# First-half sources issued by two queues, and the turning of a tile's lots two slots later

**Profile.** How to read it: one execution, slowest core, us unless ns; L and a number is a source line. 1 busy time by engine, 2 the same in 40 slices (tenths; PEclk the granted TensorE clock), 3 DMA queues, 4 the chain that set the end, 5 groups by cost and what they waited for, 6 DMA issues and landing times.

```text
span 422.9 us, 9446 instructions
## 1 busy us (share of the span) xinstructions
PE 407.8 (96%) x4072; PEld 381.8 (90%) x4072; DVE 191.8 (45%) x264; ACT 143.2 (34%) x191; POOL 256.4 (61%) x232
## 2 busy tenths in 40 slices
PE   3999999998999999999999999999999999999987
PEld 1675898898999999999999999999989999999977
DVE  1397671562437433580447351761467251735000
ACT  2554155304432343332432443233424242202222
POOL 5777787777778777887778777877787000000000
PEclk9987999999999999999999999999999999999999
DMA  7952532461265314461255216451355015420000
GB/s 237 376 218 62 163 98 34 106 182 36 35 169 143 94 23 134 109 176 15 56 144 158 76 23 162 111 145 21 87 118 166 3 17 171 127 55 2 2 2 0
DMA packets 36224, 42.85 MB, mean 101 GB/s; under 512 B 23294, under 2 KB 27109, under 8 KB 36054
## 3 DMA queue, kind: packets, MB, share of 16 engines
q1 hardware_dynamic: 28246, 38.95, 32.2%
q0 software_dynamic: 7296, 1.88, 4.6%
q10 hardware_dynamic: 640, 1.42, 1.0%
HBM read 13.62 MB, written 0.00 MB: 32 GB/s over the span
## 4 chain that ended last, share of the span: by engine, by line
PE 70%; POOL 18%; issue 6%; DMA 2%; SPq 2%; ACT 1%; DVE 1%; POOLq 0%
PE h1t_ps L714 37%; POOL rows_sb L337 18%; PE top_ps L759 14%; PE gram_ps L749 7%; PE work_ps L813 3%; PE top_ps L776 3%; PE work_ps L832 2%; SPq L252 2%; PE top_ps L769 1%; PE top_ps L768 1%; DMA source_sb<-x_sb 1%; PE top_ps L783 1%; DVE prods L570 1%; DMA rows_sb<-tbl,ids_sb 1%; DMA ids_sb<-ids 1%
## 5 line engine op out<-in xcount | busy, mean ns | idle before, releaser
L337 POOL DMA_INDIRECT rows_sb<-tbl,ids_sb x228 | 256.2, 1124 | 71.9 <-issue 69.2
L714 PE MATMUL h1t_ps<-w_sb,prods 117*128 117x128 f32 x1736 | 212.0, 277 | 0.2
L714 PEld LDWEIGHTS h1t_ps<-w_sb,prods 117*128 117x128 f32 x1736 | 200.8, 191 | 5.7 <-issue 3.1
L570 DVE TENSOR_TENSOR prods<-source_sb,x_sb 117x512 f32<-117x512 f32 x64 | 59.9, 954 | 77.9 <-DMA source_sb<-x_sb 43.0
L759 PE MATMUL top_ps<-gram,w_sb 128*128 128x128 f32 x624 | 71.1, 275 | 1.4 <-ACT gram L370 1.4
L759 PEld LDWEIGHTS top_ps<-gram,w_sb 128*128 128x128 f32 x624 | 70.3, 192 | 1.5 <-ACT gram L370 1.5
L570 DVE TENSOR_TENSOR prods<-source_sb 117x1024 f32<-117x1024 f32 x64 | 58.2, 950 | 0.0
L370 ACT ACTIVATE gram<-gram_ps 128x1280 f32<-128x1280 f32 x32 | 39.6, 1238 | 52.6 <-PE gram_ps L749 52.6
L359 ACT ACTIVATE h1t_sb<-h1t_ps 128x512 f32<-128x512 f32 x31 | 18.5, 597 | 92.7 <-PE h1t_ps L714 86.7
L749 PE MATMUL gram_ps<-spread,h1t_sb 32*128 32x80 f32 x1024 | 36.3, 278 | 1.4 <-ACT h1t_sb L359 1.4
L392 ACT ACTIVATE thrice_sb<-rows_sb 128x1584 f32<-128x1584 f32 (+1 forms) x16 | 29.3, 1832 | 21.6 <-DMA rows_sb<-tbl,ids_sb 19.4
(11 more groups left out here) (73 smaller groups left out, 241.3 us busy)
## 6 DMA issues: line engine op xcount, KB each, us to landing
source_sb<-x_sb SPq DMA_DIRECT2D x154, 156.0 KB
rows_sb<-tbl,ids_sb POOLq DMA_INDIRECT x228
hot_near<-hot_ids SPq DMA_DIRECT2D x6, 512.0 KB, 5.1
w_sb<-w SPq DMA_DIRECT2D x1, 2496.0 KB, 18.7
apart_sb<-thrice_sb SPq DMA_DIRECT2D x112, 19.5 KB
source_sb<-x_sb SPq DMA_DIRECT2D x22, 78.0 KB
prods<-hot_ids SPq DMA_DIRECT2D x2, 640.0 KB, 8.1
prods<-hot_ids SPq DMA_DIRECT2D x2, 512.0 KB, 10.1
```

Source lines behind the costliest of these rows:

```text
L337: pool.indirect_dma_start(rows_sb[t % 2][:, f, :], None, tables[f], bass.IndirectOffsetOnAxis(ap=ids_sb[:, t, f:f + 1], axis=0))\
L570: dve.tensor_tensor(to[0:ROWS, k:k + many, :], part[0:ROWS, low:low + many, :], one.to_broadcast([ROWS, many, CHUNK]), ALU.mult).then_inc( ...
L714: last = pe.matmul(h1t_ps[n % 2][:, g, :], at, w0_sb[0:rows_of(k), k, :], start=(k == 0), stop=(k == NP - 1))
```

**Timings so far.**

- time, median of 3 runs: 432.02 us (428.97 to 436.87)
- the profiled execution's time: 424.68 us
- its span: 422.9 us
- PE (TensorE matmul) busy: 407.8 us, 96%
- VectorE busy: 191.8 us, 45%
- ScalarE busy: 143.2 us, 34%
- GpSimd busy: 256.4 us, 61%
- DMA queue that SyncE and ScalarE feed most (q1), share of 16 engines: 32.2%
- GB/s, mean: 101

**Reference program.**

```python
e = jnp.stack([tbl_f[ids[:, f]] for f in range(39)], axis=1)   # batch 1024, 39 fields, 16 wide
x0 = h = e
for W in (W0, W1):                                             # 128 outputs each
    h = jnp.einsum('bfd,bqd,hfq->bhd', x0, h, W.reshape(Hout, 39, Hk))
    outs.append(h)
z = jnp.sum(jnp.concatenate(outs, axis=1), axis=2)             # 1024 x 256
h = jnp.concatenate([z, dense_ctx], axis=1)
h = jnp.maximum(h @ W_top1 + b_top1, 0.0)                      # 512
h = jnp.maximum(h @ W_top2 + b_top2, 0.0)                      # 256
y = h @ W_top3
```

**Change tried.** Two things. The four lots of tile t + 1 were turned in the slots (c, slot) = (1, 1), (1, 2), (1, 3), (2, 0) of tile t and are turned in (1, 3), (2, 0), (2, 1), (2, 2), for the tiles from 2 on. And for these tiles the DMAs of the first half's sources 3 and 4 (5 of 11) are issued by ScalarE, behind its copy of the first layer's result in chunk 2; the other 6 stay on SyncE. The second half's sources stay as they were.

```diff
--- before.py
+++ after.py
@@ -236,7 +236,17 @@
 
         def lot_slot(t, c, slot):
 
-            return {(1, 1): 0, (1, 2): 1, (1, 3): 2, (2, 0): 3}.get((c, slot)) if 1 <= t < TILES - 1 else None
+            return {(1, 3): 0, (2, 0): 1, (2, 1): 2, (2, 2): 3}.get((c, slot)) if 1 <= t < TILES - 1 else None
+
+        def by_act(t, h, j):
+
+            return t >= HOT_EARLY and h == 0 and j >= SOURCES - 1
+
+        def source_rows(t, h, j, g):
+
+            shift = (SHIFTS[g][j] if j < SOURCES else LAST[g])
+            half = slice(COLS // 2 * h, COLS // 2 * (h + 1))
+            return source_sb[F * g:F * (g + 1), h, j - 1, :], x_sb[t % 2][READ[shift]:READ[shift] + F, half]
 
         @block.sync
         def _(sp):
@@ -247,11 +257,9 @@
                              hot_ids[t:t + 1, 0:STEADY * BT].to_broadcast([128, STEADY * BT]))\
                   .then_inc(hot_ids_loaded[t % 2], 16)
 
-            def bring_source(t, h, j, g, shift):
-                half = COLS // 2
-                sp.dma_start(source_sb[F * g:F * (g + 1), h, j - 1, :],
-                             x_sb[t % 2][READ[shift]:READ[shift] + F, half * h:half * (h + 1)])\
-                  .then_inc(source_loaded[h][0 if j == 1 else 1 if j < SOURCES else 2], 16)
+            def bring_source(t, h, j, g):
+                to, of = source_rows(t, h, j, g)
+                sp.dma_start(to, of).then_inc(source_loaded[h][0 if j == 1 else 1 if j < SOURCES else 2], 16)
 
             def bring_second(t, j, g, shift):
 
@@ -275,9 +283,11 @@
                     sp.wait_ge(multiplied, STEPS * (CHUNKS * (t - 1) + 2 * h + 2))
                 for j in range(1, SOURCES):
                     for g in range(3):
-                        bring_source(t, h, j, g, SHIFTS[g][j])
+                        if not by_act(t, h, j):
+                            bring_source(t, h, j, g)
                 for g in range(2):
-                    bring_source(t, h, SOURCES, g, LAST[g])
+                    if not by_act(t, h, SOURCES):
+                        bring_source(t, h, SOURCES, g)
 
             def bring_apart(t, h):
 
@@ -410,6 +420,16 @@
                 to = x_sb[t % 2][:, :].rearrange("p (b d) -> p b d", d=D)[:, :, LOT * lot:LOT * (lot + 1)]
                 act.activation(to, bank[0:ROWS, :].rearrange("p (d b) -> p b d", d=LOT), ACT.Copy)\
                    .then_inc(turned_copied, 1)
+
+            def bring_shares(t):
+
+                act.wait_ge(turned_copied, LOTS * (t + 1))
+                act.wait_ge(multiplied, STEPS * (CHUNKS * (t - 1) + 2))
+                for j in range(1, SOURCES + 1):
+                    for g in range(3 if j < SOURCES else 2):
+                        if by_act(t, 0, j):
+                            to, of = source_rows(t, 0, j, g)
+                            act.dma_start(to, of).then_inc(source_loaded[0][1 if j < SOURCES else 2], 16)
 
             def copy_z1(t):
                 act.wait_ge(gram_copied, CHUNKS * (t + 1))
@@ -517,6 +537,8 @@
                     if lots[slot] is not None:
                         copy_lot(t + 1, lots[slot], work_ps[:, :])
                 copy_h1t(n)
+                if c == 2 and HOT_EARLY <= t + 1 < TILES:
+                    bring_shares(t + 1)
                 if n == 1:
                     triple_part(1, False)
                 if n == 2:
```

**Outcome.** The kernel now needs 10.5% more time.

The changed kernel takes 474.75 us (median of 4 runs, 471.37 to 480.72), the kernel before 430.5 us in the same comparison. The ratio is 1.1052, 95% interval 1.0998 to 1.1106: slower by some 44 us, where 8.5 us had been forecast. Ratios here are taken from the fast runs alone and medians from all runs, so the two need not agree to the last digit.

The account below looks back on a forecast made before the run. TensorE was taken as the bound, about 46.6 us a tile, with no slack at the hand-over. A stall of 1.6 us in six tiles, 9.6 us, less the 1.10 us gather wait, gave +8.5 us: 439 us, range 430 to 446.

Parts of the forecast that it names:

- Transfers start later: Source transfers before each hand-over: the last turn moves some 4.5 to 5 us later, so SyncE starts near 258.5.
- the hand-over had next to no slack: Where TensorE's next tile begins: the last product ends at 268.27, wanted at about 268.5, 0.2 us of slack.
- The share gives back 2.4 us: First-half source issues: five of eleven move to ScalarE, SyncE's six take 4.9 us, giving back 2.4 us.
- the stall of 1.6 us a tile: TensorE at each hand-over: the last product ends 2 us later against 0.2 us of slack, an estimated 1.6 us.
- The stall is paid once: TensorE at six hand-overs: the sum counts 1.6 us of stall in each tile, 9.6 us, and nothing behind it.
- The gathers' 1.1 us: The turn at 105.02: it no longer waits 1.10 us for its gathers.
- The strongest way to the other side: Source landing: two queues cover the shift and the later turn hides late gathers; then it ends at about 428 us.

**Why the prediction was wrong.**

The direction was right, and the size far off: +8.5 us was forecast, with a chance of 0.52 on a change within 2%, and about +44 us came. The main cause of the outcome is the later turning of the lots, which starts the source transfers too late, and the clock that TensorE loses in the wait: with this shift alone, and all issues left on SyncE, the kernel took 475.33 us, 1.099 times the kernel before; with the second queue alone it took 1.017 times.

**Transfers start later: right.** The forecast put their start 4.5 to 5 us later. In the trace SyncE's first issue lay 13.3 us ahead of TensorE's need and lies 9.1 us ahead of it now, 4.2 us less. That the hand-over had next to no slack was right as well: TensorE's first layer idled for 0.2 us in the whole kernel before, and in the six hand-overs for 19.6 us after.

**The share gives back 2.4 us: wrong.** This step took the pace of the issues, 0.8 us each, for the limit, and let two queues halve the count. From SyncE's first issue to the multiply of the third source it took 10.85 us before and 11.34 us after (means of the six tiles, 10.7 to 11.3 and 10.8 to 12.0), and 11.1 us with the shift alone and one queue: nothing came back. The limit is the bytes. Over such a stretch both kernels moved the same 163 GB/s, with a DMA share of 0.60 before and 0.63 after (windows of 10.8 and 11.7 us), and in its fullest 3 us 203 and 213 GB/s. By an estimate from the trace of the kernel before, one queue alone asks for as much: 156 KB in each 0.744 us is 215 GB/s. With the transfers cut to half their bytes, and the number of issues and of packets kept, the last tile's time fell from 10.77 to 6.55 us and the kernel, in one run, to 437.28 us. The Trainium skill, "DMA: Bandwidth & Descriptors", section "Issuing engines are not separate DMA queues", says just this: DMAs from any engine run on the same 16 DMA engines and interleave, and issuing from several engines saves only the time of the issuing. The traces agree. In numbers: eleven issues ended 7.0 us after the first, before 8.9 us, and the data was no earlier. So the stall of 1.6 us a tile became 3.3 us (19.6 us in six tiles, 2.6 to 3.8 each).

**The stall is paid once: wrong.** The sum had idle time only, and this is the largest term that it lacked. After each wait TensorE ran for 7 to 10 us at a granted clock of 0.50, the lower of its two levels, where the kernel before had 1.00 through all its middle tiles. Over the six tiles the same matmuls kept TensorE busy for 304.45 us, before 278.21 us: 26.2 us more, 4.4 us a tile. With 4.2 us of unread matmuls put into each wait the clock stayed at 1.00 and the kernel took 457.17 us for 474.75, though TensorE had 25 us more to do. The Trainium skill, "TensorE: Matmul & The Clock Gate", section "HAM oscillation — how this bites in real kernels", describes a loop whose DMA wait comes in every round and lets the clock fall in every round; the rows here agree, six times in one kernel.

**The gathers' 1.1 us: right and small.** The first turned lot of tile 2 waited 1.10 us and waits no longer.

**The sum itself had slips.** A start 4.7 us later with 2.4 us given back is 2.3 us, and less 0.2 us of slack 2.1 us of stall, not 1.6 us. By the forecast's own terms (the last issue at 263.4, the multiply 3.5 us behind it) the multiply of the third source comes at 266.9 and not at 266.6, and the total would have been +11.5 us. And 8.5 us on top of the 432.02 us that the kernel before had taken is 440.5 us, not 439 us. None of this explains the miss.

With what the traces show, the terms are 6 x (3.3 + 4.4) - 1.1 = 45 us, which is the 44.65 us measured over these tiles, told as a sum. The held ScalarE, 6.0 to 6.8 us a tile, was not in the sum at all. With early lots, where the sources are there in time, VectorE's compare behind the squares of the held ScalarE comes last, and the trace puts the idle time of the share there (the share costs about 7 us in all); no run with early lots takes this wait out, so that the whole 7 us are its work is not shown. With late lots it is hidden behind the late source, since putting ScalarE's squares ahead of its issues left the kernel at 472.28 us.

The strongest way to the other side, two queues landing the sources faster, is what the bytes exclude, and the gathers that it hoped to hide as well were worth 1.1 us.

**What to carry to other kernels.**

Before a queue is added, ask whether the stretch is limited by issues or by bytes: compare the GB/s of the stretch from first issue to the waiting instruction, not the spacing of the issues, and remember that an issue can be slow because the transfers behind it are. Where a transfer ends just in time, moving its start by some microseconds to spare a short wait elsewhere is paid for at the hand-over (here 4.2 us later, 3.3 us of idle time, against 1.1 us spared once). And where the waiting engine is a TensorE at full clock, count a stall of about three microseconds more than twice (here 3.3 us of idle and 4.4 us of slow time).

**What was not expected of the hardware.**

- Idle time of 2.6 to 3.8 us ahead of a tile, in one to three pieces of at most 2.9 us, was followed by 7 to 10 us at half clock in all six tiles, so a wait cost more than double. Less could be enough: with the second queue alone, 1.73 us in three pieces was followed by half clock too (window from 136 to 142 us), while 1.01 us in two pieces a few tiles on was not (window from 278 to 290 us, clock 1.00). With half the bytes, 0.58 us in two pieces was followed by half clock once (window from 133 to 136 us). So the idle time at the hand-over alone does not decide it, and what does is left open here.
- An issue is not of fixed length: SyncE's own took 0.744 us in the median before; ScalarE's beside SyncE took 1.12 us in the median and up to 2.14 us, and with 78 KB for 156 KB 0.8 us. ScalarE, which has other work to do, is blocked for that time: 6.0 to 6.8 us for five.
- Why the limit lies near 163 to 213 GB/s was not tried. The Trainium skill, "DMA: Bandwidth & Descriptors", section "Why a DMA increments its semaphore by 16 and not by 1", says that a DMA is spread over the largest number of engines up to 16 that divides its slowest dimension, which for the 39 rows here would be 13. The packet counts agree: ScalarE's 30 transfers brought 1560 packets more to its queue (2200 for 640), 52 each, which is 39 rows and 13 more. That this spread sets the limit, no run here shows.
